# First attention: ScalarE's sines moved behind the fourth group, VectorE's output evictions ahead of the maxima, and TensorE's output transposes split by the projections

### What is the reference?

```python
mul = (100.0 * pos)[..., None] * dim_mat           # pos: logarithms of box distances and ratios
emb = concatenate([sin(mul), cos(mul)], -1)
g = relu(einsum('bnmd,hd->bhnm', emb, Wg) + bg)
q, k, v = ...                                      # projections, 16 heads x 64
a = einsum('bhqd,bhkd->bhqk', q, k) / sqrt(D_K)
mn = softmax(log(clip(g, 1e-06, None)) + a, -1)
out = einsum('bhqk,bhkd->bqhd', mn, v)
x = x + tanh(g_xattn[0]) * (out @ Wo.T + bo)
```

### Which lines change?

On ScalarE, `sines` of batch b+3 comes at the end of group 3 in place of `sines` of batch b+2 at the end of group 2, and `logs` goes from group 3 to group 2. On VectorE the angle reduction of batch b+3 is finished with its clamp in group 2 (before, the clamp came in group 0 of the next batch); the eviction of the last O group of batch b-1 and of y of batch b-2 goes from group 2 to group 1, ahead of the maxima of group 2; the copy of the first half of the transposed outputs goes from the start of group 3 to the end of group 2, and that of the second half from behind P's weighting to ahead of it. On TensorE the second half of the output transposes goes behind the transposes of P and the projections of q and k of group 3.

```diff
@@ ScalarE
                         evict_g(b + 1, 2 * g + 1)
                     if known is None or known < LAST:
                         evict_qk(b + 1, 1 - par, g)
-                    if g == 2 and (known is None or known + 2 <= LAST):
-                        sines(b + 2, par)
-                    if g == 3 and (known is None or known + 4 <= LAST):
+                    if g == 1 and known == 0:
+                        sines(2, 0)
+                    if g == 2 and (known is None or known + 4 <= LAST):
                         logs(b + 4, par)
+                    if g == 3 and (known is None or known + 3 <= LAST):
+                        sines(b + 3, 1 - par)
@@ VectorE
-                    if g == 3 and not first:
-                        evict_ot(b - 1, 0)
-                    if g == 2 and known not in (0, 1):
-                        evict_y(b - 2)
+                    three, four = (known is None or known + n <= LAST for n in (3, 4))
                     if g % 2 == 0:
                         top(b, g + 1)
-                    if not (first and g < 3):
+                    if g == 3 or not (first or g == 2):
                         evict_o(b, g - 3)
+                    if g == 3 and not first:
+                        evict_ot(b - 1, 1)
                     if g == 1 and (known is None or known + 3 <= LAST):
                         prep(b + 3, 1 - par)
                     if g == 0 and (known is None or known + 2 <= LAST):
@@
                     V_.scalar_tensor_tensor(Pe[g % 2][:], G[par][:, 4 * g:4 * g + 4, :], GMIN, Pe[g % 2][:], ALU.max,
                                             ALU.mult).then_inc(s_P, 1)
-                    if g == 3 and not first:
-                        evict_ot(b - 1, 1)
                     if more:
                         evict_v(1 - par, g, vjob(b, g))
                         evict_k(b + 1, 1 - par, g)
-                    two, three, four = (known is None or known + n <= LAST for n in (2, 3, 4))
-                    if g == 0 and two:
-                        clamp(b + 2, par)
+                    if g == 2 and not first:
+                        evict_ot(b - 1, 0)
+                    if g == 0 and first:
+                        clamp(2, 0)
                     if g == 0 and four:
                         magnitude(b + 4, par)
+                    if g == 0 and three:
+                        turns(b + 3, 1 - par)
                     if g == 1 and four:
                         bound(b + 4, par)
                     if g == 1 and three:
-                        turns(b + 3, 1 - par)
-                    if g == 3 and three:
+                        whole(b + 3)
+                        turns_off(b + 3, 1 - par, 0)
+                    if g == 2 and three:
                         turns_off(b + 3, 1 - par, 1)
+                        clamp(b + 3, 1 - par)
+                    if g == 1 and not first:
+                        evict_o(b, -1)
+                    if g == 1 and known not in (0, 1):
+                        evict_y(b - 2)
                     if g % 2 == 1 and (more or g < 3):
                         top(b + (g + 1) // 4, (g + 1) % 4)
-                    if g == 2 and three:
-                        whole(b + 3)
-                        turns_off(b + 3, 1 - par, 0)
@@ TensorE
                     if g < 2 and more:
                         job_g(b + 1, 1 - par, g)
-                    if g == 3 and not first:
-                        job_ot(b - 1, 1)
                     if not (first and g == 0):
                         job_t(b, g - 1)
                     if more:
 
                         job_qk(b + 1, 1 - par, g, 1 if first else vjob(b - 1, 4), it + par)
+                    if g == 3 and not first:
+                        job_ot(b - 1, 1)
                     if more:
                         job_v(b + 1, 1 - par, g, vjob(b, g), it + par)
```

### Where does the old version spend its time?

One profiled execution on the slowest core, in us unless ns is written; L12 is line 12 of the kernel. 1 busy time (PEld: TensorE's weight loads), 2 busy tenths in 40 slices (PEclk: granted clock), 3 DMA queues, 4 the chain that ended last, 5 costly groups with the idle time before them and its releaser, 6 DMA issues.

```text
span 837.9 us, 15612 instructions
## 1 busy us (share of the span) xinstructions
PE 669.6 (80%) x4716; PEld 503.1 (60%) x4716; DVE 523.8 (63%) x1610; ACT 473.7 (57%) x1365; POOL 220.6 (26%) x324
## 2 busy tenths in 40 slices
PE   0537999899999998989878999998887877872750
PEld 0325677677777777777766677675554654542540
DVE  4634467766667667665664687866788788863210
ACT  2236467766666567666432787748776667750220
POOL 2311011101111111000032566423324444334244
PEclk9977599999999999999989999989999899985795
DMA  8322122222222222222201800000000000001322
GB/s 267 77 46 44 29 51 50 52 53 53 53 42 42 41 44 47 54 55 51 46 7 48 269 0 0 1 5 7 8 7 21 16 19 12 5 6 52 60 22 19
DMA packets 57121, 37.29 MB, mean 44 GB/s; under 512 B 6981, under 2 KB 54510, under 8 KB 56432
## 3 DMA queue, kind: packets, MB, share of 16 engines
q1 hardware_dynamic: 53744, 34.55, 17.3%
q0 software_dynamic: 3328, 2.13, 1.8%
HBM read 15.63 MB, written 5.32 MB: 25 GB/s over the span
## 4 chain that ended last, share of the span: by engine, by line
PE 60%; DVE 16%; issue 8%; ACT 7%; DMA 4%; POOL 2%; SPq 2%; DVEq 0%; ACTq 0%; POOLq 0%
PE D L1882 10%; PE A L1882 6%; PE O L1882 5%; PE T L1882 4%; PE S L634 4%; PE S L1882 4%; PE T L1932 4%; PE O L634 3%; ACT kZ L844 3%; DMA out_dram<-pad 3%; PE S L1020 2%; PE A L1020 2%; PE T L1957 2%; DVE nmx L1803 2%; PE T L1063 2%
## 5 line engine op out<-in xcount | busy, mean ns | idle before, releaser
L1607 ACT ACTIVATE Pe<-S,nmx 128x128 f32<-128x128 f32 x256 | 73.4, 378 | 92.5 <-DVE nmx L1803 92.3
L844 ACT ACTIVATE kZ<-kZ,nmx 128x128 f32<-128x128 f32 x256 | 81.8, 395 | 55.9 <-DVE nmx L920 55.9
L1882 PEld LDWEIGHTS O<-Vs,PT 128*128 128x128 f32 x512 | 67.4, 196 | 24.3 <-ACT PT L1613 12.2
L1882 PE MATMUL D<-pad,Wblk 32*128 32x512 f32 x128 | 70.5, 673 | 13.3 <-ACT Gc L1586 12.6
L1882 PE MATMUL O<-Vs,PT 128*128 128x65 f32 x512 | 67.4, 276 | 13.8 <-ACT PT L1613 6.2
L1882 PE MATMUL T<-pad,Wblk 32*128 32x512 f32 x128 | 70.5, 674 | 0.0
L1803 DVE TENSOR_REDUCE nmx<-S 128x4 f32<-128x512 f32 x64 | 43.7, 686 | 37.7 <-PE S L1882 37.7
L1828 DVE SCALAR_TENSOR_TENSOR Pe<-G,Pe 128x512 f32<-128x512 f32 x64 | 43.8, 684 | 34.2 <-ACT Pe L1607 30.6
L1613 ACT COPY PT<-T 128x512 f32<-128x512 f32 x63 | 37.4, 593 | 47.9 <-PE T L1932 47.9
L781 POOL TENSOR_TENSOR pad<-rowM,hm_rel 128x512 f32<-128x512 f32 x32 | 33.1, 1056 | 92.3 <-ACT rowM L815 75.6
L1752 DVE TENSOR_TENSOR Vs<-D,bvb 128x256 f32<-128x256 f32 x64 | 27.0, 421 | 43.1 <-PE D L1882 43.1
(11 more groups left out here) (243 smaller groups left out, 1780.6 us busy)
## 6 DMA issues: line engine op xcount, KB each, us to landing
G<-Gc SPq DMA_DIRECT2D x256, 64.0 KB
ctxS<-ctxT_dram SPq DMA_DIRECT2D x32, 64.0 KB, 2.3
slot_rows<-blank SPq DMA_DIRECT2D x1, 1048.0 KB, 8.0
pad<-slot_rows SPq DMA_DIRECT2D x8, 131.0 KB, 2.9
pad<-rel_bias_dram SPq DMA_DIRECT2D x1, 1024.0 KB, 4.8
pad<-mask_dram SPq DMA_DIRECT2D x1, 1024.0 KB, 7.0
G<-W_e_dram SPq DMA_DIRECT2D x1, 1024.0 KB, 9.0
G<-V_e_dram SPq DMA_DIRECT2D x1, 1024.0 KB, 12.4
```

Source lines behind the costliest of these rows:

```text
L844: last = nc.scalar.activation(P4[g][:, j, :], P4[g][:, j, :], ACT.Exp, bias=nmx[:, g % 2, j:j + 1])
L1607: last = nc.scalar.activation(Pe[g % 2][:, j, :], bS[g % 2][:, 128 * j:128 * j + 128], ACT.Exp, bias=nmx[:, g % 2, j:j + 1])
L1882: return M(o, l, r, start=start, stop=stop)
```

### How fast was the old version?

| | |
|---|---|
| Time, median of 3 runs (lowest to highest) | 845.24 us (844.13 to 846.35) |
| Profiled execution: own time, span | 840.0 us, 837.9 us |
| Mean granted TensorE clock of that execution | 0.904 |
| TensorE matmul busy | 669.6 us, 80% |
| VectorE busy | 523.8 us, 63% |
| ScalarE busy | 473.7 us, 57% |
| GpSimd busy | 220.6 us, 26% |
| Granted clock in windows of 30 us: 130 to 160, then 160 to 400 us | 1.00, then 0.90 to 0.94 |

### What did the forecast say?

The prediction took TensorE to set the pace in the first attention, with waits and a falling clock. 845 us - 22 (waits) + 4 (clamp give-back) - 8 (clock) = 819 us, range 804 to 835.

### Did it help?

The edit saved 4.4% of the run time.

| | before | changed |
|---|---|---|
| Time, median (lowest to highest) | 845.8 us (844.13 to 849.03), 4 runs | 806.59 us (801.23 to 810.63), 4 runs |
| Ratio, 95% interval | | 0.9563 [0.9507, 0.9619] |
| Span of the profiled execution | 837.9 us | 801.4 us |
| Its mean granted TensorE clock | 0.904 | 0.926 |
| Its 13 steady batches, together | 312.1 us | 279.2 us |

A forecast was written before the change was run, and what follows sets the result against it.

The forecast's parts named there:

- The waits: TensorE's waits in the first attention: 17.1 us (copied outputs), 3.1 (Os) and 2 of 5.1 (PT) go, 22 us.
- The give-back for VectorE's clamp: Clamp now ahead of the O eviction in the fourth group: 0.3 us a batch given back, 4 us, a guess.
- The clock: TensorE's granted clock behind the copy's wait: about 10 batches get back most of their 0.95 us, 8 us.
- The split as the main lever: Between the output transposes' halves, TensorE does P's transposes and projections: 1.48 us of cover against a 1.3 us wait.
- The rival: Sines delay ScalarE's gate evictions 2.5 us; TensorE waits 2.3 us in 13 batches, about 849 us; slower by over 0.3%: 0.08.

### Why was the prediction right, and which term was too small?

Forecast were 819 us, 804 to 835; measured are 806.6 us, against 845.8 us before, ratio 0.956 [0.951, 0.962]. That this lies inside the range owes something to luck: of the terms, the clock's was less than half of what was measured, the waits' was too high, and the part of the change that was given the most weight turned out to be worth little.

**Main cause.** In the first attention TensorE set the pace and stood idle in gaps of 0.6 to 1.4 us, and behind them the chip granted it, in ten of 13 batches, the lower of its two clock levels, 1.2 instead of 2.4 GHz, for some us, while in two batches with the same gaps it did not. The new order of the three engines shortens these gaps or takes them away. Over 13 batches (312.1 us before, 279.2 us after) TensorE's idle time fell from 26.3 to 12.1 us, and its busy time, for the same matmuls, from 285.8 to 267.1 us. So over half of the 33.0 us gained there is clock. That the fall hangs on TensorE's idleness in the gap was tried by itself: with eight transposes that nobody reads put into the main gap of the old kernel, the second half of the output transposes began as late as before (1.80 us after the first), but the batches ran at a granted clock of 1.00 instead of 0.93, in 22.3 to 22.7 us instead of 23.9 us, and the kernel took 830.2 us against 840.8 us for the old one beside it. In the old kernel four transposes took 0.61 us ahead of the gap and 1.11 us behind it. The Trainium skill, "TensorE: Matmul & The Clock Gate", section "What's actually happening", names two states of the clock, 1.2 GHz and 2.4 GHz. The traces fit this: the ratio of those two durations is 1.8. The filling also adds matmuls, and elsewhere single gaps of the same length were followed by no fall, so what exactly brings the clock down stays open.

**The waits: right in kind, 4 us too high.** Said was that 22 us of waits go and 4 us come back, 18 us net; the idle time fell by 14.2 us. The 17.1 us wait for the copied outputs went entirely, and so did that for PT (5.1 us, of which 2 us were counted). The give-back for VectorE's clamp, which now stands ahead of an eviction of outputs that TensorE's next product needs, was put at 0.3 us a batch and measured 0.6 us, 7.2 us in twelve waits. Another 3.9 us of new waits, for the gates' evictions and once for the weighted P, were not in the sum.

**The clock: the mis-sized term.** The sum had 8 us for the clock that comes back, and 18.7 us of busy time went. Two things were left out. Of each fall only the transposes of P and the projections were counted, 0.95 us; the half of the output transposes right behind the gap ran slow too, 1.11 instead of 0.61 us. And the stage's second batch lay outside the rows read: it had run at a mean clock of 0.71 and took 28.3 us before, 20.5 us after, of which 7.5 us is busy time. This part is not shown to follow from the plan. In the old kernel TensorE ran slow for some 16 us from there, behind a wait of 1.9 us for exponentials held up by the sines. The changed kernel has a wait of 2.2 us for the weighted P in its place, and is 2.2 us later where the batch begins, but the slow stretch behind that wait lasted only about 3.5 us. Why the two differ so is open.

**The split as the main lever: wrong.** TensorE was to do its projections between the two halves of the output transposes, 1.48 us of work in place of the wait for the copy; on this the prediction rested, and it gave the sines' move one sentence. But with the split undone and the rest kept the kernel took 810.9 us, ratio 0.966, and the 13 batches 280.6 us against 279.2 us, though the copy's wait was back with 16.7 us: in twelve of 13 batches that gap, mostly 1.2 us and the only one, did not lower the clock, and VectorE had caught up by the next product. With the split done alone the ratio was 0.988: the copy's wait went to 0.3 us, but 11.1 us of new waits came at the scores, for exponentials held up by the sines. With the sines put back and the rest kept the kernel took 862.4 us, 2.3% slower than before: a gap of about 1.7 us a batch for the exponentials, a clock of 0.81 to 0.87 in eleven batches, busy time 312 us. With the sines moved alone it took 854.6 us, 1.3% slower than before, with the copy's wait grown from 17.1 to 21.3 us behind the clamp. So two chains met TensorE at the end of each batch, VectorE's copy and ScalarE's exponentials behind the sines. The sines' move can't be left out, and it pays only when VectorE's lateness is met too; either the earlier evictions (0.966, the split undone) or the split with the earlier copies (0.969, O and y evicted late) was enough for most of the gain. The sizes of the split and of the earlier evictions inside the whole change, 0.010 and 0.013 of the ratio, are not apart from noise: their intervals touch or overlap.

**The rival: there, but small.** Feared was that ScalarE, pushed back by 2.5 us by its sines, would evict the gates late and hold TensorE 2.3 us a batch. TensorE waited 3.0 us for gate evictions in all, five times. In the batch looked at, the sines fell into time in which ScalarE had stood idle (2.1 us ahead of its first exponentials in the old kernel), so that those came only 0.2 us later in the batch, and ScalarE itself waited 0.44 us for the DMA still reading the previous gates. The Trainium skill, "ScalarE: Activation LUTs", section "What ACT_TABLE_LOAD costs", puts a switch of tables at about 1.28 us for the load and about 1.38 us more for a drain. Here, ahead of the sines, the load took 1.28 us and the sine began 0.01 us after its end, the load 0.03 us after the instruction ahead of it: no drain is seen, and here the measurement decides.

### What carries over to other kernels?

Where TensorE sets the pace, price an idle gap as its length plus the slow work behind it, and read that from the length of the same instruction at both clock levels, in every batch and not only in the steady ones; then look for places where the same gap was followed by no slow work, as there were some here. Before moving one wait away, look for the second chain that arrives at the same place a little later: done alone, one move brought under a third of the gain and the other lost time. A cheap test of whether a gap costs clock is to fill it with matmuls whose results nobody reads.

### What did the hardware show that was not expected?

- The sum of the idle time doesn't tell the clock. 26.3 us (two gaps close together in most batches, kernel before) went with a clock of mostly 0.93; 26.1 us in smaller pieces (split alone), with 1.00 in nine of 13 batches; 28.0 us, mostly in gaps of about 1.7 us (sines put back), with 0.81 to 0.87 in eleven; 19.0 us, with one gap of about 1.2 us in nearly every batch (split undone), with 1.00 in twelve.
- Nor do the gaps alone. Two batches of the kernel before (112.8 to 157.6 us) had the same waits as the later ones, up to 0.8 and 1.4 us, and ran at 1.00 in 22.5 and 22.3 us. With the split undone, single waits of 1.2 us left the clock at 1.00 in twelve batches, yet one of 1.21 us in the thirteenth, for ScalarE's gates, was followed by a fall. What decides between them is open.
- The next limit is near: SyncE needs 13.0 us to issue the 16 transfers that spread one batch's gates (12.7 us before the change, in longer batches), and the last one landed 3.4 us after its issue began. In the chain that ended last, SyncE's issues have 12% of the changed kernel's span, against 2% before.
